# First attention of a two-layer decoder: a second pair of score banks in the last head pairs, low parts ahead of inverses, the norm within the projection, a projection in two passes

## The edit

In the last pair of a batch scores use two pairs of banks in turn. On VectorE the low parts of batch 1's first pair come ahead of the inverses of batch 0's last pair; each value tile waits for the low part of its own bank only, and batch 1's natural-order scores start at the eleventh value tile. The output projection takes parts 0 to 6 of the contraction for four tiles, then part 7 for them, and waits for the last inverses only before part 7. The norm runs after every four tiles for both batches. Batch 1's output weights have a buffer of their own, where the turned tokens were, loaded once batch 1's projections are done.

```diff
+        with ExitStack() as c1:
+            a_xh, a_xl = sb(c1, "a_xh", [128, 2, S], FR), sb(c1, "a_xl", [128, 2, S], FR)
+        a_wo1 = sb(c, "a_wo1", [128, 8, D])
...
-        V_B = (2, 3, 6, 7)
+        V_B = (7, 6, 3, 2)
+        Y_B = ((7, 6, 3, 2), (2, 3, 4, 5))
...
 def natural(n, m):            # TensorE
+                    if n == 8:
+                        e.wait_ge(s["a_nz"], 16)
...
 def project(b):               # TensorE
-                for j in range(8):
-                    if j % 4 == 0:
-                        e.wait_ge(s["a_nz"], 16 * b + 15 + j // 4)
-                    if j >= 4:
-                        e.wait_ge(s["a_yd"], 8 * b + j - 3)
-                    for p in range(8):
-                        t = mm(e, PS[:, V_B[j % 4], 0:256], a_Z[:, p, j * 128:(j + 1) * 128], a_wo[:, p, :], p == 0, p == 7)
-                    t.then_inc(s["a_y"], 1)
+                wo = (a_wo, a_wo1)[b]
+                for j0 in (0, 4):
+                    for ps in (range(7), (7,)):
+                        e.wait_ge(s["a_nz"], 16 * b + (14 if len(ps) > 1 else 15 + j0 // 4))
+                        for j in range(j0, j0 + 4):
+                            if j >= 4 and len(ps) > 1:
+                                e.wait_ge(s["a_yd"], 8 * b + j - 3)
+                            for p in ps:
+                                t = mm(e, PS[:, Y_B[b][j % 4], 0:256], a_Z[:, p, j * 128:(j + 1) * 128], wo[:, p, :], p == 0, p == 7)
+                            if p == 7:
+                                t.then_inc(s["a_y"], 1)
...
 value projection              # TensorE
-                        e.wait_ge(s["a_low"], 32 * b + 4)
+                        e.wait_ge(s["a_low"], 32 * b + v + 1)
...
-                    if v % 3 != 1 and m < 16:
+                    if m < 16 and (v >= 10 and v % 5 < 4 if b else v % 3 != 1):
                         natural(n0, m)
                         m += 1
-                    if v == 25:
+                    if v == 25 + 5 * b:
                         rows_turned(n0)
...
 scores                        # TensorE; ScalarE's exponential reads the same s0
+                    s0 = 2 if nxt or t % 2 == 0 else 0
                     for half in range(2):
-                        if x:
+                        if x and (nxt or t == 0):
                             e.wait_ge(s["a_exp"], 2 * g - 1 + half)
+                        elif x and t > 1:
+                            e.wait_ge(s["a_exp"], 2 * g - 3 + half)
+                        elif x:
+                            e.wait_ge(s["a_mhd"], n + 1)
-                        mm(e, PS[:, 2 + half, :], KH[n % 2][a][:, ks], QS[n % 2][a][:, cs], True, False)
+                        mm(e, PS[:, s0 + half, :], KH[n % 2][a][:, ks], QS[n % 2][a][:, cs], True, False)
...
 def project(b):               # VectorE
-                    if b == 1 and jj % 4 == 3:
+                    if jj % 4 == 3:
                         pump([norm_steps(e, own, list(range(jj - 3, jj + 1)),
                                          {i: (s["a_yd"], i + 1) for i in range(jj - 3, jj + 1)})], 99)
...
 batch loop                    # VectorE
                 if b:
                     project(0)
-                    slow = [norm_steps(e, own, list(range(8)), {i: (s["a_yd"], i + 1) for i in range(8)})]
...
-                    pump(slow, 1)
                 if b == 0:
                     turned(1)
+                    first_pair(8)
                 for half in range(2):
                     pump([inverse(n0 + 7, half, half)], 3)
-                if b == 0:
-                    first_pair(8)
...
 loads                         # SyncE
-                if n % 8 == 7:
-                    e.wait_ge(s["a_pv"], N_G * (n // 8 + 1))
-                    e.wait_ge(s["a_add"], 112 * (n // 8 + 1))
+                if n == 7:
+                    e.wait_ge(s["a_pv"], N_G)
+                    e.wait_ge(s["a_add"], 112)
                     e.dma_start(a_wo[:, :, :], A["w_o"].rearrange("(c p) n -> p c n", p=128)).then_inc(s["a_wo"], 16)
+            e.wait_ge(s["a_pj"], 64)
+            e.dma_start(a_wo1[:, :, :], A["w_o"].rearrange("(c p) n -> p c n", p=128)).then_inc(s["a_wo"], 16)
```

More of the change, by code:

```diff
@@ L20 @@
 C_BK, C_BQ, C_B1, C_MB1, C_LQ, C_LK = 0, 2, 4, 12, 76, 80
-SEMAPHORES = ("normed io0 io1 io2 io3 t_xl a_max t_tr a_wp a_pj a_low a_cp a_mhd a_n a_rw a_exp a_z a_pv a_add a_dn a_wo "
-              "a_ve a_nz a_yd a_y ident a_vw a_vp a_zero row0 row1 a_s t_xh a_qk a_wr a_vr cols c_l1 c_kv c_wqs c_qe c_q "
+SEMAPHORES = ("normed io0 io1 io2 io3 t_xl a_max t_tr a_wp a_pj a_low a_cp a_mhd a_nz a_n a_rw a_exp a_z a_pv a_add a_dn "
+              "a_wo a_ve a_yd a_y ident a_vw a_vp a_zero row0 row1 a_s t_xh a_qk a_wr a_vr cols c_l1 c_kv c_wqs c_qe c_q "
               "c_kT c_sub c_s c_E c_e0 c_aT c_vd c_et c_ol c_o m_w2 m_g0 m_a m_gl m_fin m_y m_gate c_l2 m_p7 c_exp c_oh "
@@ L104, in program @@
         c = ExitStack()
-        a_xh, a_xl = sb(c, "a_xh", [128, 2, S], FR), sb(c, "a_xl", [128, 2, S], FR)
         a_V = sb(c, "a_V", [128, 8, 1024])
@@ L416, in pe_l0 @@
                     ks, ms = slice(k * 128, (k + 1) * 128), list(maxima_at(t)) if nxt else []
+                    s0 = 2 if nxt or t % 2 == 0 else 0
                     for half in range(2):
-                        if x:
+                        if x and (nxt or t == 0):
                             e.wait_ge(s["a_exp"], 2 * g - 1 + half)
+                        elif x and t > 1:
+                            e.wait_ge(s["a_exp"], 2 * g - 3 + half)
+                        elif x:
+                            e.wait_ge(s["a_mhd"], n + 1)
                         cs = slice(half * 512, half * 512 + 512)
-                        mm(e, PS[:, 2 + half, :], KH[n % 2][a][:, ks], QS[n % 2][a][:, cs], True, False)
+                        mm(e, PS[:, s0 + half, :], KH[n % 2][a][:, ks], QS[n % 2][a][:, cs], True, False)
                         if t == 0:
                             e.wait_ge(s[f"row{n % 2}"], 32 * (n // 2 + 1))
-                        mm(e, PS[:, 2 + half, :], KL[n % 2][a][:, ks], QM[n % 2][a][:, cs], False, True).then_inc(s["a_s"], 1)
+                        mm(e, PS[:, s0 + half, :], KL[n % 2][a][:, ks], QM[n % 2][a][:, cs], False, True).then_inc(s["a_s"], 1)
                         if nxt and half == 0 and t in (1, 2):
@@ L518, in act_l0 @@
                         e.wait_ge(s["a_s"], 2 * g + half + 1)
-                        e.activation(a_P[:, g % N_P, half * 512:half * 512 + 512], PS[:, 2 + half, :],
+                        e.activation(a_P[:, g % N_P, half * 512:half * 512 + 512], PS[:, s0 + half, :],
                                      ACT.Exp).then_inc(s["a_exp"], 1)
@@ L534, in dve_l0 @@
         def dve_l0(e, own):
-            slow = []
             def turned(b):
@@ L585, in project @@
                     e.wait_ge(s["a_y"], jj + 1)
-                    e.scalar_tensor_tensor(X[:, jj, :], X[:, jj, :], 2.0, PS[:, V_B[jj % 4], 0:256],
+                    e.scalar_tensor_tensor(X[:, jj, :], X[:, jj, :], 2.0, PS[:, Y_B[b][jj % 4], 0:256],
                                            ALU.mult, ALU.add).then_inc(s["a_yd"], 1)
-                    if b == 1 and jj % 4 == 3:
+                    if jj % 4 == 3:
                         pump([norm_steps(e, own, list(range(jj - 3, jj + 1)),
```

## The program it belongs to

```python
def _L0_attn_ref(x, w_q, w_k, w_v, w_o):
    scale = 1.0 / jnp.sqrt(jnp.asarray(D_K, dtype=jnp.float32))
    q = jnp.einsum('bsd,hdk->bhsk', x, w_q)
    k = jnp.einsum('bsd,hdk->bhsk', x, w_k)
    v = jnp.einsum('bsd,hdk->bhsk', x, w_v)
    scores = jnp.einsum('bhqk,bhmk->bhqm', q, k) * scale
    weights = jax.nn.softmax(scores, axis=-1)
    z = jnp.einsum('bhqm,bhmk->bhqk', weights, v)
    b, h, s, dk = z.shape
    z = jnp.transpose(z, (0, 2, 1, 3)).reshape(b, s, h * dk)
    z = jnp.einsum('bse,ed->bsd', z, w_o)
    return x + z
...
x = _layernorm(x + _L0_attn_ref(x, L0_attn_w_q, L0_attn_w_k, L0_attn_w_v, L0_attn_w_o), axis=-1)
x = _layernorm(x + _L0_xattn_ref(x, ctx_1024, ...), axis=-1)
x = _layernorm(x + _L0_ffn_ref(...), axis=-1)
x = _layernorm(x + _L1_attn_ref(...), axis=-1)
x = _layernorm(x + _L1_xattn_ref(...), axis=-1)
x = _layernorm(x + _L1_ffn_ref(...), axis=-1)
```

## Where the time went without the edit

| | us |
|---|---|
| median of 3 runs | 2653.01 (2650.12 to 2658.31) |
| profiled execution, its own time | 2644.34 |
| its span | 2642.5 |
| TensorE busy | 2399.9 (91%) |
| VectorE busy | 1683.8 (64%) |
| ScalarE busy | 1255.5 (48%) |
| GpSimd busy | 895.9 (34%) |
| chain that ended last, TensorE's share | 75% |

### Its profile

How to read it: one execution, slowest core, us unless ns; L and a number is a source line. 1 busy time by engine, 2 the same in 40 slices (tenths; PEclk the granted TensorE clock), 3 DMA queues, 4 the chain that set the end, 5 groups by cost and what they waited for, 6 DMA issues and landing times.

```text
span 2642.5 us, 35259 instructions
## 1 busy us (share of the span) xinstructions
PE 2399.9 (91%) x13520; PEld 1707.8 (65%) x13520; DVE 1683.8 (64%) x3023; ACT 1255.5 (48%) x1967; POOL 895.9 (34%) x474
## 2 busy tenths in 40 slices
PE   8999998999999879899999999999799999995762
PEld 7555545745554559789898888898456666554521
DVE  5666755378675344877534433435788888879968
ACT  4565554255565224344444444444266656562442
POOL 3777775176776450200302210301230000303323
PEclk9999999999999989899999999999899999998885
DMA  2000001000000030000101101000333433310000
GB/s 78 13 19 19 13 13 44 13 13 13 25 13 9 17 120 1 33 1 1 64 1 33 33 5 37 9 1 1 90 88 89 93 86 85 83 34 14 1 1 32
DMA packets 57431, 88.08 MB, mean 33 GB/s; under 512 B 13992, under 2 KB 37808, under 8 KB 57264
## 3 DMA queue, kind: packets, MB, share of 16 engines
q1 hardware_dynamic: 56992, 85.70, 12.3%
q10 hardware_dynamic: 272, 0.13, 0.0%
HBM read 37.16 MB, written 2.10 MB: 15 GB/s over the span
## 4 chain that ended last, share of the span: by engine, by line
PE 75%; DVE 15%; ACT 4%; issue 3%; POOL 1%; DMA 1%; SPq 0%; ACTq 0%; DVEq 0%; POOLq 0%
PE PS L85 74%; DVE m_gl L1095 2%; DVE s_nm L1551 2%; ACT a_P L519 2%; ACT a_QS L469 1%; DVE X L271 1%; DVE st_s L232 1%; DVE x_E L1989 1%; DVE x_rd L1974 1%; POOL f_H L2182 1%; DVE a_nm L566 1%; DVE x_sm L1994 1%; DVE st_r L258 0%; DVE a_QS L552 0%; DVE st_r L262 0%
## 5 line engine op out<-in xcount | busy, mean ns | idle before, releaser
L1095 DVE TENSOR_TENSOR m_gl<-m_g,m_gh 128x512 fp32r<-128x512 f32 x288 | 257.9, 901 | 384.1 <-ACT m_g L934 384.1
L674 POOL TENSOR_TENSOR a_sum<-a_sum,a_P 128x1024 f32<-128x1024 f32 x192 | 455.9, 2374 | 81.5 <-ACT a_P L519 58.7
L519 ACT ACTIVATE a_P<-PS 128x512 f32<-128x512 f32 x512 | 295.4, 597 | 300.3 <-PE PS L85 292.5
L931 ACT ACTIVATE m_gh<-PS,cols 128x512 fp32r<-128x512 f32 x288 | 198.4, 689 | 467.6 <-PE PS L85 467.6
L566 DVE TENSOR_REDUCE a_nm<-PS 128x1 f32<-128x1024 f32 x256 | 302.2, 1215 | 133.0 <-PE PS L85 131.6
L1551 DVE TENSOR_REDUCE s_nm<-PS 128x1 f32<-128x512 f32 x512 | 330.9, 682 | 76.0 <-PE PS L85 73.5
L85 PE MATMUL PS<-m_w2h,m_gh 128*128 128x256 f32 x1152 | 323.7, 281 | 18.9 <-DVE m_gl L1095 18.7
L85 PE MATMUL PS<-m_w2l,m_gh 128*128 128x256 f32 x1152 | 322.2, 280 | 0.0
L85 PE MATMUL PS<-m_w2h,m_gl 128*128 128x256 f32 x1152 | 322.1, 280 | 0.0
L1449 ACT ACTIVATE s_P<-PS 128x1024 f32<-128x1024 f32 x256 | 248.1, 1022 | 106.6 <-PE PS L85 106.2
L85 PE MATMUL PS<-a_QS,a_KH 128*128 128x512 f32 x512 | 224.7, 439 | 17.9 <-ACT a_P L519 16.0
(11 more groups left out here) (286 smaller groups left out, 4187.6 us busy)
## 6 DMA issues: line engine op xcount, KB each, us to landing
m_raw<-in_m_w SPq DMA_DIRECT2D x16, 1024.0 KB, 5.1
s_Q<-s_T SPq DMA_DIRECT2D x128, 128.0 KB, 2.4
s_K<-s_T SPq DMA_DIRECT2D x128, 128.0 KB, 2.4
a_KH<-a_KH SPq DMA_DIRECT2D x64, 128.0 KB, 2.3
a_wr<-in_w_qk SPq DMA_DIRECT2D x16, 256.0 KB, 2.8
X<-in_x SPq DMA_DIRECT2D x4, 512.0 KB, 6.0
a_P<-in_w_v SPq DMA_DIRECT2D x8, 256.0 KB, 5.6
a_P<-in_w_o SPq DMA_DIRECT2D x2, 1024.0 KB, 5.8
```

The costliest lines, as they stand in the source:

```text
L519: e.activation(a_P[:, g % N_P, half * 512:half * 512 + 512], PS[:, 2 + half, :], ACT.Exp).then_inc(s["a_exp"], 1)
L674: e.tensor_tensor(o[:, :], a_P[:, (g - 1) % N_P, :] if k == 1 else o[:, :], a_P[:, g % N_P, :], ALU.add).then_inc(s["a_add"], 1)
L931: e.activation(m_gh[r][:, :], PS[:, 4 + n % 3, :], func, bias=cols[:, bcol:bcol + 1]).then_inc(s["m_gh"], 1)
L1095: e.tensor_tensor(m_gl[r][:, :], m_g0[r][:, :], m_gh[r][:, :].bitcast(F32), ALU.subtract).then_inc(s["m_gl"], 1)
```

## Timing with the edit

Run time went down by 1.4%.

The changed kernel takes 2616.61 us (median of 4 runs, 2610.01 to 2624.42) against 2655.41 us before (4 runs, 2650.12 to 2658.31): ratio 0.9857 with the interval 0.9824 to 0.9891, so 29 to 47 us less. The profiled execution took 2624.42 us, its span 2622.6 us (2642.5 before). In the two traces the first attention ends 29.9 us earlier: the next part's first transpose comes at 907.74 instead of 937.61 us.

| stretch | before, us | after, us |
|---|---|---|
| batch 0's last pair, start of its first sum to end of its last | 37.98 | 34.82 |
| last sum to first value matmul of batch 1 | 17.39 | 11.28 |
| value projection | 33.39 | 32.66 |
| batch 0's output projection | 28.53 | 28.54 |
| batch 1's pairs, to the issue of the last pair's maxima row | 338.79 | 327.42 |

The account below looks back on a forecast made before the run. TensorE was taken to carry the first attention's path, standing still at three seams. Terms 3 + 7.1 - 1 + 7 + 4.2 + 3 = 23.3 us off 2653.0 gave 2629.7, say 2629 us, between 2617 and 2642.

Parts of the forecast that it names:

- the late maxima: Batch 1's first pair: maxima must fit behind the inverses, within the last 22 value tiles; about 1 us charged.
- Norm: Behind batch 0's output projection: half the norm moves under it, ending maxima waits of 9.4 us; net 7 us gained.
- Last pairs: Last pair of each batch: second score banks remove most waits, GpSimd's sums bind at 34.4 us; 3 us gained each.
- Seam between the batches: End of batch 0: with low parts ahead of the inverses, value weights bind the first value projection; 7.1 us gained.
- Last projection: End of batch 1: weights loaded early, projection starts behind the totals, first pass covers the inverses; 4.2 us gained.

## Review

### Why the prediction was mostly right, and too low in one term, the norm's

The forecast was 2629 us, 23 to 24 us faster, between 2617 and 2642; measured were 2616.61 us, 38.8 us below the median before (29 to 47 by the interval), four tenths of a microsecond below the range. In the traces the attention ends 29.9 us earlier.

**The main cause** is that TensorE stands still less at three seams of the first attention, with the same arithmetic: at the end of batch 0, behind batch 0's output projection and at the end of batch 1. The largest piece, 11.4 of the 29.9 us, is the norm of batch 0 leaving the space between batch 1's row maxima: with the norm alone put back, batch 1's pairs took 339.7 us instead of 327.4, 12.3 more, and the kernel 2629.86 us. The next are the order at the batches' seam with 4.1 us (15.4 against 11.3 us from the last sum to the first value matmul when undone), the early weights and the two passes of the last projection with 4.2 us (43.0 against 38.8 from the last sum to the next part), and the second pair of score banks with 7.1 us in all (5.0 at the end of batch 0 and 2.1 at the end of batch 1). Undone one by one they cost 12.3 + 4.1 + 4.2 + 7.1 = 27.7 us, near the 29.9; the pieces meet at the same seams, so the sum is a rough check only.

The attention gained 6.6 us more than the 23.3 that were summed up. The norm brought 4.4 more than its term and the late maxima 1.7 (0.7 gained for 1 charged); 2.2 us lie ahead of the last pairs' sums, for which there was no term; the sums brought 0.3 more, the seam's order and the last projection 1.0 and 1.1 less than their terms.

**Norm: mechanism misread, size off.** The step said: TensorE waited 9.4 us for row maxima in batch 1's first pairs because norm steps are threaded between them, and 2 us come back as delayed low parts, so net 7 us. Measured were 11.4 us, and both numbers were off. The waits named after the maxima are not all that late maxima cost: batch 0's pairs, which have no norm between them, took 326.6 us in the profile before and batch 1's 338.8 us, so the yardstick stood there and said 12.2. The 2 us didn't come: the second half of the norm ends at 503.1 us and the low parts follow at once, the first natural-order matmul at 507.75 us waits for nothing, and the pairs take 0.8 us more than batch 0's. And it was taken for a matter of VectorE's own steps between the maxima; it is not. With 37 spare steps in the same places, of statistics and aggregates, the pairs took 328.6 us; with 13 of these turned into 6-column products of two SBUF operands 342.8 us. Such a product lasts until the GpSimd sum that runs beside it ends (583.98 and 583.95 us in one case, within 0.03 us in all ten), 1.1 to 2.1 us for 0.16, and the maximum behind it and TensorE behind that wait along. Within the output projection GpSimd is idle, and the norm's products on four columns take 0.16 us. The Trainium skill, "SBUF — State Buffer", section "Who interferes with whom", says that a VectorE instruction with two SBUF inputs contends with a GpSimd instruction that reads SBUF and that such contention is an exclusive lock; the ends above agree. Two tensor inputs were not needed for it: the norm's TENSOR_SCALAR steps with one tensor as input stretched as well (1.08 to 1.66 us). An aggregate kept its 0.17 us beside running sums.

**Last pairs: right.** The step said that GpSimd's 14 sums of about 2.46 us become the bound and give 3 us per batch. They ran without a gap and took 34.8 us instead of 38.0, in both batches; on one pair of banks they took 38.0 us again. What it missed lies behind them. At the end of batch 0 TensorE is ahead of the sums, has turned the next tokens when the last one ends and makes the totals 0.3 us behind it instead of 2.2. With one pair of banks the inverses come later, TensorE stands 2.3 us for them within the value projection, and the seam loses 5.0 us and not only 3.2. At the end of batch 1 the lead turns into a stand of 3.70 us, the totals then run at the granted clock 0.50 and take 3.68 us instead of 1.94; from the last sum to the next part the changed kernel takes 38.8 us and, with one pair of banks, a stand of 1.45 us and the clock at 1.00, 36.2 us. So 2.6 of the 3.2 us are given back there (1.6 to 2.9 by the four other runs with two pairs of banks and this projection, 37.8 to 39.1 us); the 2.1 us lost by undoing are the other 0.5 and 1.6 us ahead of the sums, a stretch that took 9.1 us in some runs and 10.7 in others (10.8 with two pairs of banks too, when only the order at the batches' seam was undone), so it is not laid to the banks.

**Seam between the batches: right.** The step said that the value weights bind once the low parts come first, 7.1 us and 3 us of sums earlier. The first value matmul came 9.9 us earlier, right behind its weights (436.39 and 436.34 us). Measured against the last sum that is 6.1 us of the 7.1, since the weights themselves came 1.0 us later behind it. The 1 us charged for late maxima didn't come: TensorE waited for none in the value projection, which took 32.7 us instead of 33.4.

**Last projection: right in kind.** The step said 4.2 us, the wait for the weights. It started 2.6 us sooner after the last sum (3.8 instead of 6.3 us); the other 1.7 us went to the totals at the lower clock. That undoing it cost 4.2 us, the very number of the forecast, is luck: 2.1 us are the later start, and 2.1 are a projection that ran partly at the lower clock after a second stand, of 3.77 us, for the weights.

**What stays open.** The times fell by 9 us more than the traces show for the attention, and the two traced spans differ by 19.9 us only. No stage of the rest was changed; from the attention's end to the end of the span it took 1704.9 us in the profile before, 1714.9 after, and 1702.2 to 1711.7 in the six other profiles. The shortest of these owes 6.0 us to one VectorE step that came ahead of a GpSimd instruction (last section); the rest of the spread has no cause here. 29.9 us lie within the interval of the ratio, and the six runs give no place of the change where the rest could be.

### What to carry to other kernels

A VectorE step threaded into gaps is not charged at its own duration: beside GpSimd work, a step on 8 columns with its operands in SBUF lasted up to 2.1 us for 0.16, until a GpSimd instruction of 2.4 us ended, and what was queued behind it paid. Look for small steps with two very different durations in the trace, and put them where GpSimd is idle. When a stage exists twice and only one copy carries the extra work, the difference of the two whole stages is a better price than the waits that the profile names.

### What the runs showed of the hardware that was not expected

A faster engine can lose its clock by waiting: after 3.70 us without a matmul TensorE's totals ran at the granted clock 0.50 in the changed kernel, after 1.45 us at 1.00, which was worth 2.6 us up to the next part. The length of the stand alone does not decide it. In five other runs the stand was 3.68 to 3.71 us, and the same totals took from 1.94 us, with the clock at 1.00 throughout, to 3.68 us, with the clock down before they began.

The same meeting of VectorE and GpSimd sits right behind the attention, untouched by the change: the step that splits a query weight (128x512, both operands in SBUF) took 4.86 us beside a GpSimd subtraction of 4.55 us in the changed kernel, and 0.69 us in the run with the last projection undone, where it came ahead of GpSimd's work. There the time from the first transpose to the first query matmul was 11.4 us instead of 17.4.
